# SiLU in one ScalarE step for two conv units and the gate, with a new instruction order

## The edit

The conv results of unit 2 and of the own unit, and the gate, get `ACT.Silu` in one ScalarE step, the conv ones in place. The 11 GpSimd products of these units and the 4 VectorE products of the gate are gone, as is the wait of these steps for a free Sigmoid buffer. Units 0 and 1 keep the old way. TensorE waits for the new semaphore `silu_a` for units 2 and 3. The step lists of all four engines are new throughout, from the first stage on.

```diff
+ONE_STEP = PRE - 1
...
+        silu_a = sem("late_xBC_ready")
...
             elif kind == "B":
-                pe.wait_ge(silu_l, conv_at(u, LCT - 1) + 1)
+                silu_wait(pe, u, LCT - 1)
...
             elif kind == "z":
-                nc.scalar.activation(zs[:, n, :], src[:], ACT.Sigmoid, scale=wi_scale[:, 1:2]).then_inc(zsig_r, 1)
-                return
+                ins = nc.scalar.activation(zs[:, n, :], src[:], ACT.Silu, scale=wi_scale[:, 1:2])
...
             at = conv_at(u, n)
             conv_done(act, u, n)
+            src = xc[:, n, :] if u == OWN else xc_light[:, n, :]
+            if u >= ONE_STEP:
+                nc.scalar.activation(src, src, ACT.Silu).then_inc(silu_a, 1)
+                return
             if at >= 2:
                 act.wait_ge(silu_l, at - 1)
-            src = xc[:, n, :] if u == OWN else xc_light[:, n, :]
             nc.scalar.activation(csig[at % 2], src, ACT.Sigmoid).then_inc(csig_r, 1)
...
+        def silu_wait(eng, u, n):
+
+            if u < ONE_STEP:
+                eng.wait_ge(silu_l, conv_at(u, n) + 1)
+            else:
+                eng.wait_ge(silu_a, conv_at(u, n) - conv_at(ONE_STEP, 0) + 1)
...
-        def dve_gate_silu(dve, n):
-            key = ("z", OWN, n)
-            dve.wait_ge(zsig_r, n + 1)
-            front_kept(nc.vector.scalar_tensor_tensor(out=zs[:, n, :], in0=front(key)[:], scalar=wi_scale[:, 1:2],
-                                                      in1=zs[:, n, :], op0=ALU.mult, op1=ALU.mult), key)
```

The late part of ScalarE's list, before and after:

```diff
-        dts.2.6 dts.2.7 B.1.0 c.2.3 c.2.4 c.3.0 stack.0 decays.0 decays.1 decays.2 decays.3 c.3.1 decays.4
-        decays.5 decays.6 csig.2.0 csig.2.1 c.3.2 c.3.3 csig.2.2 csig.2.3 decays.7 decays.8 c.3.4 decays.9
-        decays.10 seg.2.0 decays.11 decays.12 decays.13 csig.2.4 csig.3.0 c.3.5 csig.3.1 csig.3.2 B.2.0 csig.3.3
-        z.3.0 csig.3.4 z.3.1 csig.3.5 decays.14 decays.15 decays.16 decays.17 decays.18 btok.0 decays.19 xb.0
-        btok.1 z.3.2 xb.1 z.3.3 sqr.0 gt.0 btok.2 xb.2 sqr.1 gt.1 xb.3 btok.3 apply.F.4 gt.2 xhi.4.0 sqr.2
-        xhi.4.1 sig.4.0 sqr.3 gt.3 hhi.4.0 sig.4.1 w3last sig.4.2 hhi.4.1 hhi.4.2 sig.4.3 apply.F.5 sig.4.4
...
+        B.1.0 dts.2.5 csig.2.0 dts.2.6 csig.2.1 dts.2.7 c.2.4 c.3.0 stack.0 csig.2.2 csig.2.3 decays.0 decays.1
+        decays.2 decays.3 c.3.1 c.3.2 decays.4 decays.5 c.3.3 decays.6 decays.7 decays.8 decays.9 c.3.4
+        decays.10 decays.11 decays.12 decays.13 seg.2.0 decays.14 decays.15 csig.2.4 z.3.0 csig.3.0 csig.3.1
+        c.3.5 csig.3.2 csig.3.3 B.2.0 z.3.1 csig.3.4 csig.3.5 decays.16 decays.17 w3last decays.18 btok.0
+        decays.19 xb.0 z.3.2 btok.1 xb.1 sqr.0 btok.2 z.3.3 gt.0 xb.2 sqr.1 gt.1 btok.3 xb.3 gt.2 apply.F.4
+        sqr.2 xhi.4.0 xhi.4.1 gt.3 sqr.3 sig.4.0 sig.4.1 hhi.4.0 apply.F.5 sig.4.2 xhi.5.0 hhi.4.1 hhi.4.2
...
```

More of the change, by code:

```diff
@@ L88 @@
     "tensor": parsed("""
[L89 to L103, removed]
+        wsum.0 wsum.1 keep.0 T.0.0 T.0.1 keep.1 keep.2 wsum.2 up.0.0 up.0.1 up.0.2 T.1.0 up.0.3 T.1.1 up.0.4
@@ new lines @@
+        up.0.5 down.0.0 down.0.1 up.1.0 down.0.2 wnorm.0.0 up.1.1 down.0.3 down.0.4 up.1.2 down.0.5 T.2.0 T.2.1
+        up.1.3 up.1.4 down.1.0 down.1.1 up.1.5 down.1.2 up.2.0 T.3.0 up.2.1 t.0.0 up.2.2 t.0.1 down.1.3 T.3.1
+        down.1.4 down.1.5 dt.0.0 c.0.0 up.2.3 c.0.1 up.2.4 down.2.0 c.0.2 down.2.1 up.2.5 down.2.2 c.0.3 up.3.0
+        c.0.4 down.2.3 up.3.1 down.2.4 up.3.2 down.2.5 t.1.0 up.3.3 t.1.1 seg.0.0 up.3.4 dt.1.0 X.0.0 X.0.1
+        X.0.2 up.3.5 X.0.3 c.1.0 down.3.0 c.1.1 down.3.1 c.1.2 down.3.2 down.3.3 down.3.4 down.3.5 c.1.3 B.0.0
@@ new lines @@
+        c.1.4 t.2.0 t.2.1 ds.0.0 t.3.0 t.3.1 seg.1.0 dt.2.0 X.1.0 dt.3.0 X.1.1 c.2.0 X.1.2 X.1.3 c.2.1 c.2.2
+        c.2.3 B.1.0 c.2.4 c.3.0 ds.1.0 decays.0 decays.1 c.3.1 c.3.2 c.3.3 decays.2 decays.3 decays.4 decays.5
+        c.3.4 decays.6 decays.7 decays.8 decays.9 decays.10 decays.11 decays.12 decays.13 seg.2.0 decays.14
+        decays.15 X.2.0 z.3.0 X.2.1 X.2.2 c.3.5 ct.2.0 decays.16 X.2.3 B.2.0 z.3.1 xt.0 decays.17 ds.2.0 bg.0
+        decays.18 decays.19 skipx.0 tds.0 xt.1 yst.0 yoff.0 z.3.2 xt.2 bg.1 diag.0 yst.1 yoff.1 tds.1 turn.0
@@ L104 @@
+        skipx.1 z.3.3 bg.2 diag.1 yoff.2 yst.2 out.0 skipx.2 bg.3 xt.3 diag.2 turn.1 tds.2 out.1 yst.3 skipx.3
+        turn.2 yoff.3 diag.3 T.4.0 out.2 T.4.1 turn.3 up.4.0 up.4.1 out.3 up.4.2 tt.0 up.4.3 up.4.4 down.4.0
+        tt.1 down.4.1 up.4.5 down.4.2 up.5.0 up.5.1 down.4.3 up.5.2 down.4.4 up.5.3 up.5.4 down.4.5 down.5.0
+        up.5.5 down.5.1 down.5.2 down.5.3 down.5.4 down.5.5
     """),
     "vector": parsed("""
-        stats.F.0 thr.0 aggr.F.0 var.F.0 quant.0 thr.1 quant.1 stats.F.1 aggr.F.1 var.F.1 xlo.0.0 xlo.0.1 thr.2
@@ L107 @@
[L107 to L126, removed]
@@ L127 @@
-        aggr.F.4 var.F.4 g.3 t1.3 m.3 t2.3 xlo.4.0 ms.2 xlo.4.1 y.3 fin.2 gate.3 stats.F.5 hid.4.0 aggr.F.5 ms.3
-        var.F.5 hid.4.1 hid.4.2 fin.3 stats.F.6 aggr.F.6 var.F.6 hid.4.3 xlo.5.0 hid.4.4 xlo.5.1 hid.4.5 hid.5.0
-        hid.5.1 hid.5.2 hid.5.3 hid.5.4 res.4 hid.5.5 res.5
+        stats.F.0 aggr.F.0 var.F.0 thr.0 quant.0 thr.1 quant.1 xlo.0.0 xlo.0.1 stats.F.1 aggr.F.1 var.F.1 thr.2
+        hid.0.0 hid.0.1 quant.2 stats.F.2 hid.0.2 hid.0.3 aggr.F.2 var.F.2 hid.0.4 hid.0.5 stats.F.3 aggr.F.3
@@ new lines @@
+        winorm var.F.3 hid.1.0 setup hid.1.1 res.0 hid.1.2 stats.M.0 hid.1.3 aggr.M.0 var.M.0 hid.1.4 hid.1.5
+        wilo.0 hid.2.0 wilo.1 hid.2.1 res.1 hid.2.2 stats.M.1 conv.0.0.0 aggr.M.1 conv.0.0.1 conv.0.0.2 hid.2.3
+        conv.0.0.3 conv.0.1.0 var.M.1 conv.0.1.1 conv.0.1.2 conv.0.1.3 hid.2.4 conv.0.2.0 conv.0.2.1 conv.0.2.2
+        hid.2.5 conv.0.2.3 dts.0.8 dts.0.9 conv.0.3.0 dts.0.10 hid.3.0 dts.0.11 dts.0.12 conv.0.4.0 dts.0.13
+        conv.0.3.1 conv.0.4.1 dts.0.15 conv.0.3.2 conv.0.3.3 hid.3.1 dts.0.16 conv.0.4.2 conv.0.4.3 hid.3.2
@@ new lines @@
+        res.2 stats.M.2 aggr.M.2 w.0 xwl.0.0 hid.3.3 xwl.0.1 xwl.0.2 xwl.0.3 hid.3.4 conv.1.0.0 conv.1.0.1
+        conv.1.0.2 conv.1.0.3 conv.1.1.0 var.M.2 conv.1.1.1 hid.3.5 conv.1.1.2 conv.1.1.3 conv.1.2.0 conv.1.2.1
+        conv.1.2.2 conv.1.2.3 res.3 dts.1.8 stats.M.3 aggr.M.3 dts.1.9 dts.1.10 var.M.3 dts.1.11 conv.1.3.0
+        dts.1.12 conv.1.4.0 dts.1.13 conv.1.3.1 conv.1.4.1 conv.1.3.2 conv.1.3.3 conv.1.4.2 dts.1.15 dts.1.16
+        conv.1.4.3 state.0 xnlo.3.0 xnlo.3.1 w.1 xwl.1.1 xwl.1.0 dts.3.0 dts.3.1 xwl.1.2 conv.2.0.0 xwl.1.3
@@ new lines @@
+        conv.2.0.1 conv.2.1.0 conv.2.0.2 conv.2.1.1 conv.2.0.3 conv.2.1.2 dts.3.8 conv.2.1.3 dts.3.9 conv.2.3.0
+        dts.3.10 conv.2.2.0 dts.3.11 conv.2.2.1 dts.3.12 dts.3.13 conv.2.3.1 dts.3.14 conv.2.2.2 dts.3.15
+        dts.2.8 dts.3.16 dts.2.9 dts.3.17 conv.2.3.2 conv.2.2.3 conv.2.4.0 dts.2.10 conv.2.3.3 conv.3.0.0
+        dts.2.11 conv.2.4.1 dts.2.12 stack.1 conv.2.4.2 conv.2.4.3 dts.2.13 conv.3.0.1 conv.3.1.0 conv.3.0.2
+        conv.3.1.1 conv.3.2.0 dts.2.15 conv.3.2.1 conv.3.1.2 dts.2.16 conv.3.1.3 conv.3.3.0 conv.3.2.2 state.1
@@ new lines @@
+        conv.3.4.0 conv.3.0.3 conv.3.4.1 conv.3.3.1 conv.3.4.2 conv.3.3.2 conv.3.2.3 conv.3.3.3 conv.3.4.3 w.2
+        xwl.2.1 xwl.2.0 ct.2.0 xwl.2.2 conv.3.5.0 xwl.2.3 conv.3.5.1 conv.3.5.2 conv.3.5.3 xdt.0 state.2 g.0 m.0
+        xdt.1 t2.0 t1.0 g.1 s.0 xdt.2 y.0 gate.0 m.1 t2.1 t1.1 g.2 ms.0 s.1 y.1 gate.1 t2.2 m.2 t1.2 g.3 xdt.3
+        fin.0 ms.1 m.3 y.2 s.2 gate.2 fin.1 stats.F.4 aggr.F.4 var.F.4 t1.3 t2.3 y.3 xlo.4.0 gate.3 ms.2 xlo.4.1
+        fin.2 stats.F.5 aggr.F.5 var.F.5 ms.3 hid.4.0 hid.4.1 fin.3 stats.F.6 aggr.F.6 var.F.6 hid.4.2 xlo.5.0
@@ L130 @@
+        hid.4.3 hid.4.4 xlo.5.1 hid.4.5 hid.5.0 hid.5.1 hid.5.2 hid.5.3 hid.5.4 hid.5.5 res.4 res.5
     """),
     "scalar": parsed("""
[L132 to L140, removed]
@@ L141 @@
-        dts.3.2 dts.3.3 c.2.0 dts.3.4 dts.3.5 dts.2.2 dts.3.6 dts.3.7 dts.2.3 c.2.1 dts.2.4 c.2.2 dts.2.5
-        dts.2.6 dts.2.7 B.1.0 c.2.3 c.2.4 c.3.0 stack.0 decays.0 decays.1 decays.2 decays.3 c.3.1 decays.4
-        decays.5 decays.6 csig.2.0 csig.2.1 c.3.2 c.3.3 csig.2.2 csig.2.3 decays.7 decays.8 c.3.4 decays.9
-        decays.10 seg.2.0 decays.11 decays.12 decays.13 csig.2.4 csig.3.0 c.3.5 csig.3.1 csig.3.2 B.2.0 csig.3.3
-        z.3.0 csig.3.4 z.3.1 csig.3.5 decays.14 decays.15 decays.16 decays.17 decays.18 btok.0 decays.19 xb.0
@@ L146 @@
-        btok.1 z.3.2 xb.1 z.3.3 sqr.0 gt.0 btok.2 xb.2 sqr.1 gt.1 xb.3 btok.3 apply.F.4 gt.2 xhi.4.0 sqr.2
-        xhi.4.1 sig.4.0 sqr.3 gt.3 hhi.4.0 sig.4.1 w3last sig.4.2 hhi.4.1 hhi.4.2 sig.4.3 apply.F.5 sig.4.4
-        hhi.4.3 apply.F.6 xhi.5.0 xhi.5.1 sig.4.5 hhi.4.4 hhi.4.5 sig.5.0 sig.5.1 hhi.5.0 hhi.5.1 sig.5.2
-        sig.5.3 hhi.5.2 sig.5.4 hhi.5.3 sig.5.5 hhi.5.4
+        abs.0 abs.1 apply.F.0 abs.2 xhi.0.0 xhi.0.1 sig.0.0 sig.0.1 apply.F.1 hhi.0.0 hhi.0.1 sig.0.2 xhi.1.0
+        sig.0.3 hhi.0.2 xhi.1.1 hhi.0.3 sig.0.4 sig.0.5 wisq hhi.0.4 sig.1.0 hhi.0.5 apply.F.2 sig.1.1 wihi
@@ new lines @@
```

(31 more changed lines are left out.)

13 lines of the change are left out of this document (6 added, 7 removed).

## The computation

```python
x = x + 0.5 * ffn(layernorm(x), w1, w2, w3)          # hidden = sigmoid(x1) * x2, ternary weights
x = x + mixer(layernorm(x), ...)
x = x + 0.5 * ffn(layernorm(x), w1, w2, w3)

# mixer:
proj = hidden_states @ W_in * mup_vector
z, xBC, dt = jnp.split(proj, [D_SSM, D_SSM + CONV_DIM], axis=-1)
xp = jnp.pad(xBC, ((0, 0), (K - 1, 0), (0, 0)))
conv = conv_b + sum((conv_w[:, k] * xp[:, k:k + L] for k in range(K)))
xBC = jax.nn.silu(conv)
...
state = state * dA_t[..., None, None] + (dt_t[..., None] * x_t)[..., None] * B_t[:, :, None, None, :]
y_t = jnp.einsum('bghps,bgs->bghp', state, C_t)
...
y = y.reshape(B, L, D_SSM)
g = y * jax.nn.silu(z)
g = g * jax.lax.rsqrt(jnp.mean(jnp.square(g), axis=-1, keepdims=True) + EPS) * norm_w
out = g @ W_out
```

## The kernel as it stood

| what | value |
|---|---|
| time, median of 3 | 240.93 us |
| profiled execution: time; span of its slowest core | 241.88 us; 240.3 us |
| TensorE busy | 199.7 us (83%) |
| ScalarE (ACT) busy | 177.8 us (74%) |
| VectorE (DVE) busy | 174.7 us (73%) |
| GpSimd (POOL) busy | 158.3 us (66%) |
| conv product on GpSimd, light units: count; mean | 15; 1276 ns |
| conv Sigmoid on ScalarE, light and own: count; mean | 21; 627 and 628 ns |
| one `ACT_TABLE_LOAD` | 1283 ns |
| share of the chain that ended last: PE; issue; POOL; DVE; ACT | 44%; 15%; 13%; 12%; 9% |

### Profiler output for the unedited kernel

How to read it: one execution, slowest core, us unless ns; L and a number is a source line. 1 busy time by engine, 2 the same in 40 slices (tenths; PEclk the granted TensorE clock), 3 DMA queues, 4 the chain that set the end, 5 groups by cost and what they waited for, 6 DMA issues and landing times.

```text
span 240.3 us, 6145 instructions; the slowest of 8 cores (237.2 to 240.3 us)
## 1 busy us (share of the span) xinstructions
PE 199.7 (83%) x1889; PEld 126.7 (53%) x1889; DVE 174.7 (73%) x421; ACT 177.8 (74%) x355; POOL 158.3 (66%) x178
## 2 busy tenths in 40 slices
...
GB/s 110 295 271 261 64 94 3 0 3 0 0 5 0 0 0 4 0 3 3 0 4 0 0 1 4 0 0 3 0 4 4 3 3 3 4 0 3 3 3 87
DMA packets 9456, 7.47 MB, mean 31 GB/s; under 512 B 4752, under 2 KB 8528, under 8 KB 9424
## 3 DMA queue, kind: packets, MB, share of 16 engines
...
...
## 4 chain that ended last, share of the span: by engine, by line
PE 44%; issue 15%; POOL 13%; DVE 12%; ACT 9%; DMA 4%; POOLq 0%; ACTq 0%; DVEq 0%; SPq 0%
PE bank L536 11%; DMA x<-x_in 4%; PE bank L570 4%; PE bank L1209 4%; PE bank L723 4%; PE bank L1071 3%; PE bank L769 3%; PE bank L1172 2%; PE bank L714 2%; DVE xc_light L996 2%; POOL xc_light L904 2%; PE bank L700 2%; DVE statsF L460 2%; ACT xn_mixer L499 1%; POOL xnT L860 1%
## 5 line engine op out<-in xcount | busy, mean ns | idle before, releaser
L536 PE MATMUL bank<-shared,w12T 128*128 128x512 f16 x176 | 41.3, 379 | 0.2 <-DVE shared L635 0.2
L996 DVE SCALAR_TENSOR_TENSOR xc_light<-bank,cw,xc_light 128x509 f32<-128x509 f32 (+2 forms) x45 | 33.3, 740 | 0.4 <-issue 0.2
L723 PE MATMUL bank<-xnT,wi 128*128 128x512 f16 x126 | 29.8, 379 | 2.0 <-DVE seam L969 1.9
L674 POOL TENSOR_TENSOR shared<-shared 128x512 f16<-128x512 f32 (+1 forms) x24 | 27.7, 1159 | 5.1 <-ACT shared L668 4.4
L536 PEld LDWEIGHTS bank<-shared,w12T 128*128 128x128 f16 x176 | 16.9, 98 | 17.6 <-issue 1.0
L659 DVE SCALAR_TENSOR_TENSOR shared<-bank,shared 128x512 f32<-128x512 f32 (+1 forms) x24 | 16.4, 684 | 12.7 <-ACT shared L650 11.5
L570 PE MATMUL bank<-w3T,shared 128*128 128x256 f16 (+1 forms) x192 | 24.2, 272 | 0.7 <-POOL shared L674 0.7
L1227 ACT ACTIVATE XB<-xdt 32x128 f32<-32x128 f32 x64 | 19.7, 308 | 3.2 <-PE bank L1172 2.5
L570 PEld LDWEIGHTS bank<-w3T,shared 128*128 128x128 f16 (+1 forms) x192 | 18.4, 97 | 6.6 <-issue 1.6
L904 POOL TENSOR_TENSOR xc_light<-xc_light,g 128x512 f32<-128x512 f32 x15 | 19.0, 1276 | 3.3 <-ACT g L898 3.3
L723 PEld LDWEIGHTS bank<-xnT,wi 128*128 128x128 f16 x126 | 12.0, 98 | 14.9 <-issue 3.7
...
## 6 DMA issues: line engine op xcount, KB each, us to landing
...
```

The source lines that it names most:

```text
L536: ins = nc.tensor.matmul(dst[0:n, :], w12T[:, k, col:col + n], xsplit[f][j][:, k, 0:pass_tokens(f)], start=(k == 0 and j == 0), stop=(k == ...
L674: nc.gpsimd.tensor_tensor(low, src, high, ALU.subtract).then_inc(hlo_ready, 1)
L723: ins = nc.tensor.matmul(dst[:], wi16[jw][:, k, col:col + P], xnT[:, jx, k, :], start=(i == 0), stop=(i == len(PRODUCTS) - 1))
L996: ins = nc.vector.scalar_tensor_tensor(out=dst[:, shift:], in0=src[:, 0:UNIT - shift], scalar=cw[:, n, tap:tap + 1], in1=dst[:, shift:], o ...
```

## Timing with the edit

Faster: a run takes 3.2% less time than it did.

The changed kernel takes 233.5 us (median of 4 runs, 233.31 to 233.81) where the kernel before took 240.9 us in the same session: a ratio of 0.968, 95% interval 0.9639 to 0.9721, that is 7.4 us or 3.2% faster. The profiled execution's slowest core, core 7 in both traces, has a span of 231.8 us against 240.3 us.

The account below looks back on a forecast made before the run. The prediction took TensorE as the bound where the change acts, busy 58.23 of 60 us between 144 and 204 us. Its terms, 1.0 + 1.5 - 0.8 = 1.7 us won, gave 239.2 us, range 236.4 to 241.8 us.

Parts of the forecast that it names:

- The 8.1 us of idle time after 204 us: After 204 us, in the gating of the last tiles and the last FFN: a hole of 8.1 us, no gain counted.
- The hole between 126 and 144 us: Between 126 and 144 us, 6.3 us with VectorE busy 17.84 of 18: new early order may fill part, 1.5 us won.
- the full stretch behind it: Between 144 and 204 us, TensorE busy 58.23 of 60 us: at most 1.8 us to win, 1.0 us counted.
- The removed GpSimd products: Behind each late Sigmoid: own unit's first transposes could start 2 to 3 us sooner, but TensorE already fills that time.
- The extra table load: At the last FFN's first Sigmoid: one more load of 1.28 us if Silu has another table, 0.8 us counted as lost.

## Review

### Why the prediction was wrong

The prediction was 239.2 us, with a range of 236.4 to 241.8. The kernel took 233.5 us.

**The main cause.** The 7.4 us come from two new stretches of the instruction lists, and the first of them works only with the one-step SiLU. TensorE's work from the first matmul of the own unit's decay factors to the first tile of its scan takes 36.3 us instead of 40.4, because the second unit's state update (3.67 us of matmuls) now runs ahead of it, in a hole. The other 0.4 us are about what the one-step SiLU gives there in the old lists too, 0.55 us. From there to the end it takes 57.0 us instead of 60.2 (medians of eight cores; 4.1 + 3.2 = 7.3 us). With the one-step SiLU in the old lists the kernel took 241.43 us (ratio 1.0003), with the new lists and the old SiLU 240.28 us (0.996), with both 233.5 us (0.968). With only the end of the lists put back, the changed kernel took 238.61 us, 5.1 us more.

**The 8.1 us of idle time after 204 us** were named and then left out of the sum. This is the step that failed: the term stood at nothing, and the end of the lists was worth 3.2 us against the kernel before, and 5.1 us by the run with the old end put back. It was not idle time that belonged to the work there. On all eight cores TensorE waited 2.02 to 2.05 us for a layernorm at the transposes of the last FFN, which stood ahead of the matmuls of the last scan tile; the last input of these was complete 1.5 us before that wait ended, and the new lists make it sooner too. Behind the wait the clock fell, to a mean of 0.74 between 204 and 216 us on the slowest core, so that eight matmuls took 3.57 us instead of 1.89. The core whose clock did not fall took 59.1 us for the stretch that takes 57.0 in the changed kernel, so 2.1 us are order alone; the slowest core took 61.8 us, so the clock is at most another 2.7. The page before showed the clock (5 tenths in one slice, where every other has 9) and the windows gave 0.91 for 204 to 240 us; neither was read as a cost. In the changed kernel all eight cores have 1.00 between 204 and 216 us.

**The hole between 126 and 144 us and the full stretch behind it, counted as 1.5 and 1.0 us won.** The hole was the right place, and it was worth more than was counted. The new list runs the second unit's state update at 133.53 us, ahead of the decay matmuls, instead of at 148.20, in the hole that VectorE's full stretch leaves; TensorE did 14.61 us of work between 126 and 144 us instead of 11.70, and by the last decay matmuls it was 3.2 us ahead. The bound of 1.8 us for the full stretch was drawn from the idle time in it, 60 less 58.23 us; but a step that moves out of a full stretch shortens it by its own length, whatever the idle time. The 1.0 us counted there did not come out as less idle time: TensorE was idle for 5.15 us between 144 and 204 us instead of 1.8. The two terms together are 4.1 us against 2.5 counted.

**The removed GpSimd products, "work is moved, not saved", were given nothing beyond that 1.0 us.** Nearly right for the old order: the one-step SiLU alone shortened the way to the first scan tile by 0.55 us, 39.8 instead of 40.4, the rest took 0.2 us longer by the median core and 1.1 us by the fastest, and the time did not move. Wrong for the new one: with the old SiLU in the new lists that way took 41.9 us instead of 36.3, while the end stayed as fast as in the changed kernel (57.2 against 57.0 us). Two things are seen there. First, the products are not free for VectorE. Four GpSimd products that nobody waits for, put into the changed kernel between 135 and 146 us, cost 1.6 us (235.12 us): VectorE's product of two SBUF tensors grew from 0.42 to 1.20 us, and the first decay matmul waited 2.03 us instead of 1.20. The Trainium skill, page "GPSIMD Engine Reference", section "Specifications", says that GpSimd shares its SBUF interfaces with VectorE and contends with VectorE instructions in a 2-port mode or with two SBUF inputs. This trace agrees: the steps with two SBUF inputs grew, the conv step that reads PSUM stayed at 0.73 us. Second, the own unit's products take 7.60 us together and TensorE waits 2.17 us for them. The new lists with the old SiLU took 240.28 and 240.55 us in two placings of the gate's products, so the loss is not one of where those stand; the products on GpSimd stood in the same place in both.

**The extra table load.** The mechanism was right, its size was 0.8 us too much for the changed kernel. The last FFN's first Sigmoid does load a table (14 loads in all against 13, 1.28 us each), but the new end has matmuls to run beside it, and no wait of 0.2 us or more for that Sigmoid stands on TensorE. With the old end it does cost: TensorE waits 1.25 us there in the old lists with the one-step SiLU, and 1.24 us when the old end was put back into the changed kernel, so part of the 5.1 us of that run is this load. The Trainium skill, page "ScalarE: Activation LUTs", section "What ACT_TABLE_LOAD costs", gives about 1283 ns for the load and about 2.66 us for a whole switch; here the load is 1283 ns too, but the step behind it starts 1.32 us after the step before it has ended (156.17 to 157.49 us), so the measured switch is half of that figure.

**What stays open.** The new end is worth 0.6 to 1.1% on the old head of the lists and 2.0% on the new one. Two things seen in the traces go that way: a pause of 1.4 to 1.6 us where the old head meets the new end, and the table load that the old end waits for once the SiLU is one step. Neither was taken out by itself. That the wait for the layernorm brings the fall of the clock was not shown either: the same wait is there on the one core whose clock stayed at 1.00, and no kernel moved only the transposes. Nor was the one-step SiLU of the gate separated from that of the conv.
